# Causal attention in sets of two heads, a normalisation in another VectorE form, and a later second half of the first weight fusion

## The edit

Three things change. The normalisation becomes `scalar_tensor_tensor`, with the reciprocal root broadcast as a tensor. The second half of the first layer's fusion moves from the up-front part to the first step of the pipeline, behind its projections of q and k, and the token copies of the first two steps go from VectorE to ScalarE. The causal attention works in eight sets of two heads: a unit is two heads of an item, the second pass follows 19 units behind, the first three items of sets 0 and 1 are interleaved, rows of maxima are sent by set and ahead of the loads of groups 2 and 3, and the values of two heads are split in even and odd blocks of 32 columns, so that four blocks of output rows are still in use.

```diff
-                    dve.tensor_scalar(XHB[b % 2], XSB[b % 3], meanvar[:, b % 3, 0:1], rn[:, st % 2, 2 * HEADS:2 * HEADS + 1],
-                                      ALU.subtract, ALU.mult).then_inc(s["norm_f"], 1)
+                    dve.scalar_tensor_tensor(XHB[b % 2], XSB[b % 3], meanvar[:, b % 3, 0:1],
+                                             rn[:, st % 2, 2 * HEADS:2 * HEADS + 1].to_broadcast([P, P]),
+                                             ALU.subtract, ALU.mult).then_inc(s["norm_f"], 1)
...
             norm_tensor(pe, 1, lambda c: chunk(XS, c), "gated", lambda c: c + 1)
-            first_fuse(1)
...
                 if st + 3 < G:
                     project_qk(st)
+                if st == -3:
+                    first_fuse(1)
...
             for st in range(-3, LAST_STEP):
                 att_scalar(st)
+                if st == -3:
+                    first_fused(1)
+                if st < -1:
+                    for c in (2 * (st + 3), 2 * (st + 3) + 1):
+                        first_tokens(c)
...
             for st in range(-3, LAST_STEP):
                 att_vector(st)
-                if st < -1:
-                    for c in (2 * (st + 3), 2 * (st + 3) + 1):
-                        first_tokens(c)
                 chunk_vector(st)
...
-        TOTAL = NG * ITEMS
-        LAG = 16
...
+        SETS = HEADS // SH2
+        TOTAL = SETS * ITEMS
+        LAG = 19
+        SETS_IN_GROUP = GH // SH2
+        FIRST_OF = [(0, n) for n in range(3)] + [(1, n) for n in range(3)] \
+            + [(u, n) for u in range(2) for n in range(3, ITEMS)] + [(u, n) for u in range(2, SETS) for n in range(ITEMS)]
...
-            for g in range(1, NG):
-                if g >= 2:
-                    sp.wait_ge(s[f"stacks_in{g - 1}"], 16 * 2 * PARTS)
-                load_piece(sp, g, 0, NC, f"stacks_in{g}", [0, 1], [0])
+            load_piece(sp, 1, 0, NC, "stacks_in1", [0, 1], [0])
...
-            max_rows(0)
-            max_rows(1)
-            sp.wait_ge(s["pv2"], ITEMS)
+            for u in range(2):
+                max_rows(u)
+                sp.wait_ge(s[f"neg_rows{u}"], 16 * SH2)
+                load_piece(sp, u + 2, 0, NC, f"stacks_in{u + 2}", [0, 1, 2], [0, 1, 2])
+            max_rows(2)
+            group_over(0)
...
+                blocks = PTE[i % len(PTE)].rearrange("p x (b n) -> p x b n", n=HALF_BLOCK)
                 for kt, at, width in places(n)[0]:
-                    for h in range(GH):
-                        m = pe.matmul(PB[4][32 * h:32 * h + 9, columns(kt):OWN], VG[g][:, h, kt, :],
-                                      PTE[i % 3][:, h, at:at + width],
-                                      start=(n == 0), stop=(n == ITEMS - 1), skip_group_check=True)
+                    for y in range(2):
+                        lo = kt + (kt + y) % 2
+                        b0 = at // HALF_BLOCK + lo - kt
+                        for x in range(SH2):
+                            if lo < NT:
+                                rows = 32 * (2 * x + y)
+                                m = pe.matmul(PB[4][rows:rows + 9, 128 * h0 + lo // 2 * HALF_BLOCK:128 * h0 + OWN // 2],
+                                              VG[g][:, h0 + x, kt, :],
+                                              blocks[:, x, b0:at // HALF_BLOCK + NT - kt:2, :],
+                                              start=(n == 0), stop=(n == ITEMS - 1), skip_group_check=True)
                 m.then_inc(s["pv2"], 1)
...
             for at in range(TOTAL + LAG + 5):
                 i = at - LAG
                 if 0 <= i < TOTAL:
-                    second_scores(i, 0)
+                    second_scores(i)
                 if at < TOTAL:
-                    first_pass(at, 1)
-                if 0 <= i < TOTAL:
-                    second_scores(i, 1)
+                    first_pass(at)
                 if 1 <= i <= TOTAL:
                     second_values(i - 1)
```

More of the change, by code:

```diff
@@ L125, in build_program @@
         GH = 4
+        SH2 = 2
+        HALF_BLOCK = 32
         NG = HEADS // GH
@@ L137, in build_program @@
         mxw = sb("mxw", [P, 4 * DH])
[L138 to L145, removed]
+        mxp = mxw[:, 0:2 * SH2 * OB * OB].rearrange("p (u h q k) -> p u h q k", u=2, h=SH2, q=OB)
+        mxa = sb("mxa", [P, SH2 * OB])
+        nneg = sb("nneg", [P, SH2 * OB])
+        nhi = sb("nhi", [P, SH2 * OB], bf16)
+        nmid = sb("nmid", [P, SH2 * OB], bf16)
+        nparts = wA[:, 3, 0:PARTS * SH2 * OB].rearrange("p (h a n) -> p h a n", h=SH2, a=PARTS)
+        nrest = wA[:, 3, 64:64 + SH2 * OB]
+        nT = hh[0:PARTS * SH2 * OB, 4, 0:P].bitcast(bf16).rearrange("p (a n) -> p a n", a=2)
         o_inv = sb("o_inv", [P, 16])
@@ L158, in build_program @@
         XPICK = [SQ[:, x, :] for x in range(2)]
-        PTE = [V2, V3, hh[:, 0:4, :]]
+        PTE = [r[:, x:x + 2, :] for r in (V2, V3, hh[:, 0:4, :]) for x in (0, 2)]
         PAIR = [D01, D23, D67]
@@ L366, in build_program @@
         assert len(FIRST) == ITEMS
-        TOTAL = NG * ITEMS
-        LAG = 16
[L370 to L376, removed]
+        SETS = HEADS // SH2
[4 more added lines that the diff above has]
+            + [(u, n) for u in range(2) for n in range(3, ITEMS)] + [(u, n) for u in range(2, SETS) for n in range(ITEMS)]
+        assert len(FIRST_OF) == TOTAL
+        UNITS = [(kind, at) for at in range(TOTAL + LAG) for kind in ("S", "F")
+                 if (LAG <= at if kind == "S" else at < TOTAL)]
         UNIT_NO = {u: m for m, u in enumerate(UNITS)}
@@ L387, in released_by, with max_end, group_end, place_of @@
                 return None, 0
[L388 to L393, removed]
+            kind, at = UNITS[m]
+            return ("exp2", at - LAG + 1) if kind == "S" else ("max1", at + 1)
+        def max_end(at):
+            return FIRST_OF[at][0] if 0 <= at < TOTAL and FIRST_OF[at][1] == ITEMS - 1 else None
+        def group_end(i):
+            return i // (SETS_IN_GROUP * ITEMS) if 0 <= i < TOTAL and (i + 1) % (SETS_IN_GROUP * ITEMS) == 0 else None
+        def place_of(u, n):
+            return u, u // SETS_IN_GROUP, SH2 * (u % SETS_IN_GROUP), n
         NX = NE + 1
@@ L698, in _, with max_rows, group_over @@
             ones(NG - 1)
-            for g in range(1, NG):
-                if g >= 2:
-                    sp.wait_ge(s[f"stacks_in{g - 1}"], 16 * 2 * PARTS)
-                load_piece(sp, g, 0, NC, f"stacks_in{g}", [0, 1], [0])
-            def max_rows(g):
-                sp.wait_ge(s["neg_copied"], g + 1)
-                for h in range(GH):
-                    sp.dma_start(QST[g][KR:KEND, h * OWN:(h + 1) * OWN].rearrange("r (x n) -> r x n", n=P),
-                                 nT[h * PARTS * OB:(h + 1) * PARTS * OB, g % 2, :]).then_inc(s[f"neg_rows{g % 2}"], 16)
-            max_rows(0)
-            max_rows(1)
-            sp.wait_ge(s["pv2"], ITEMS)
+            load_piece(sp, 1, 0, NC, "stacks_in1", [0, 1], [0])
+            def max_rows(u):
+                g, h0 = place_of(u, 0)[1:3]
+                sp.wait_ge(s["neg_copied"], u + 1)
+                for x in range(SH2):
+                    h = h0 + x
+                    sp.dma_start(QST[g][KR:KEND, h * OWN:(h + 1) * OWN].rearrange("r (x n) -> r x n", n=P),
+                                 nT[x * PARTS * OB:(x + 1) * PARTS * OB, u % 2, :]).then_inc(s[f"neg_rows{u % 2}"], 16)
+            def group_over(g):
+                sp.wait_ge(s["pv2"], (g + 1) * SETS_IN_GROUP * ITEMS)
+            for u in range(2):
[4 more added lines that the diff above has]
+            group_over(0)
             sp.dma_start(EW1, t["ew1"].rearrange("e p n -> p e n")).then_inc(s["moew_in"], 16)
-            max_rows(2)
-            sp.wait_ge(s["pv2"], 2 * ITEMS)
+            for u in range(3, 5):
+                max_rows(u)
+            group_over(1)
             sp.dma_start(EW2, t["ew2"]).then_inc(s["moew_in"], 16)
-            max_rows(3)
-            sp.wait_ge(s["neg_turned"], NG)
+            for u in range(5, SETS):
+                max_rows(u)
+            sp.wait_ge(s["neg_turned"], SETS)
             sp.dma_start(bias2, t["bias2"]).then_inc(s["moew_in"], 16)
-            sp.wait_ge(s["pv2"], 3 * ITEMS)
+            group_over(2)
             sp.dma_start(SW1, t["sw1"]).then_inc(s["moew_in"], 16)
@@ L819, in keep_own, with split_max @@
                     pool.tensor_tensor(now, XPICK[0], so_far, ALU.add).then_inc(s["own_kept"], 1)
[L821 to L825, removed]
+            def split_max(u):
+                pool.wait_ge(s["max_all"], u + 1)
+                if u >= 1:
+                    pool.wait_ge(s["neg_turned"], u)
                 pool.tensor_scalar(nneg[:, :], mxa[:, :], -1.0, None, ALU.mult).then_inc(s["neg"], 1)
-                pool.wait_ge(s["neg"], g + 1)
+                pool.wait_ge(s["neg"], u + 1)
                 pool.tensor_copy(nhi[:, :], nneg[:, :]).then_inc(s["neg_split"], 1)
-                pool.wait_ge(s["neg_split"], 3 * g + 1)
```

(126 more changed lines are left out.)

14 lines of the change are left out of this document (5 added, 9 removed).

## The program it belongs to

```python
x = x + _L0_attn_ref(_layernorm(x, axis=-1), ...)
x = x + _L0_ffn_ref(_layernorm(x, axis=-1), ...)
x = x + _L1_attn_ref(_layernorm(x, axis=-1), ...)
x = x + _L1_ffn_ref(_layernorm(x, axis=-1), ...) 
...
# one of the six layers
x = attn_layer(shift_tokens(x), Wqkv[i], q_scale[i], k_scale[i], Wo[i]) + x
x = ffn_layer(shift_tokens(x), ln_g[i], ln_b[i], W1[i], b1[i], W2[i], b2[i]) + x
...
# ffn_layer
mu = x.mean(-1, keepdims=True)
var = ((x - mu) ** 2).mean(-1, keepdims=True)
xn = (x - mu) / jnp.sqrt(var + 1e-05) * g + bln
...
# causal attention
scores = jnp.einsum('bhcd,bhsd->bhcs', qi, k) * scale
scores = jnp.where(mask, scores, jnp.finfo(scores.dtype).min)
p = jax.nn.softmax(scores, axis=-1)
return (None, jnp.einsum('bhcs,bhsd->bhcd', p, v))
```

## The kernel as it stood

| | |
|---|---|
| time, median of 3 | 2009.2 us (2001.46 to 2014.65) |
| profiled execution, its own time | 1995.58 us |
| its span, slowest core | 1993.8 us |
| busy over the span: TensorE matmul / VectorE / ScalarE / GpSimd | 95% / 84% / 70% / 65% |
| chain that ended last | TensorE 65%, VectorE 14%, issue 8%, GpSimd 8%, DMA 3% |
| up-front part, pipeline, causal attention and experts | about 0 to 70, 70 to 1700, 1700 to 1994 us |

### One profiled run, no edit

The page is one execution under the profiler, slowest core; times in us unless marked ns, Lnnn a source line. Parts: engine busy times, 40 slices in busy tenths (PEclk is TensorE's granted clock), DMA queues, the critical chain, the costliest instruction groups (busy, mean ns, idle before and its releaser), DMA issues.

```text
span 1993.8 us, 65744 instructions; the slowest of 8 cores (1979.9 to 1993.8 us)
## 1 busy us (share of the span) xinstructions
PE 1889.1 (95%) x27710; PEld 1170.4 (59%) x27710; DVE 1666.6 (84%) x2285; ACT 1392.8 (70%) x2193; POOL 1292.0 (65%) x576
## 2 busy tenths in 40 slices
PE   7789999999999999999999999999999997769989
PEld 4455666666666666666666666666666655513444
DVE  5798999999989998999999999999999994476413
ACT  1356877777788888888888888878888776305643
POOL 1698777777777877778777777777887771101100
PEclk9899999999999999999999999999999999869989
DMA  3023343333433334433334333343333333251110
GB/s 103 8 70 85 84 112 73 74 84 76 123 77 78 83 78 101 102 82 77 92 84 120 77 76 88 76 124 77 72 78 77 75 70 70 62 118 43 54 44 6
DMA packets 101869, 157.12 MB, mean 79 GB/s; under 512 B 51309, under 2 KB 68406, under 8 KB 101182
## 3 DMA queue, kind: packets, MB, share of 16 engines
q1 hardware_dynamic: 99634, 150.55, 30.6%
q10 hardware_dynamic: 1944, 2.36, 0.6%
HBM read 44.37 MB, written 3.03 MB: 24 GB/s over the span
## 4 chain that ended last, share of the span: by engine, by line
PE 65%; DVE 14%; issue 8%; POOL 8%; DMA 3%; ACT 1%; SPq 1%; DVEq 0%; POOLq 0%; ACTq 0%
PE D L1639 13%; POOL rn L762 7%; PE D L1602 6%; PE D L1665 6%; PE D L1595 6%; PE D L1622 5%; PE D L1572 5%; PE D L1651 3%; PE D L1490 3%; DVE ss L1128 3%; DVE TOK L1245 3%; PE D L1503 3%; PE D L1539 2%; DVE XC L1241 2%; PE D L1807 2%
## 5 line engine op out<-in xcount | busy, mean ns | idle before, releaser
L762 POOL TENSOR_TENSOR rn<-ss,mhalf 128x33 f32<-128x33 f32 (+2 forms) x102 | 553.2, 5423 | 163.7 <-DVE ss L1130 152.4
L909 ACT ACTIVATE VBUF<-D 128x512 f32<-128x512 f32 x384 | 228.8, 597 | 268.2 <-PE D L1639 257.5
L1639 PE MATMUL D<-WB,XN 128*64 128x512 f32 x1536 | 375.3, 609 | 0.0
L861 ACT ACT_TABLE_LOAD x187 | 239.9, 1283 | 4.1 <-PEq L1982 0.7
L1245 DVE TENSOR_TENSOR TOK<-D,wA 128x1024 f32<-128x1024 f32 x192 | 232.6, 1211 | 0.0
L766 POOL TENSOR_TENSOR hh<-hh,rr 128x1024 f32<-128x1024 f32 x96 | 182.6, 1902 | 74.6 <-DVE rr L1183 74.4
L1128 DVE TENSOR_REDUCE ss<-TOK 128x32 f32<-128x2048 f32 x96 | 218.5, 2276 | 0.0
L770 POOL TENSOR_TENSOR XC<-XC,TOK 128x1024 f32<-128x1024 f32 x64 | 151.7, 2371 | 99.8 <-DVE TOK L1245 99.8
L1622 PEld LDWEIGHTS D<-kTb,qTb 64*32 64x32 f32 x12288 | 146.4, 105 | 89.2 <-issue 80.2
L1602 PE MATMUL D<-WB,XN 128*128 128x512 f32 x384 | 186.3, 608 | 8.0 <-DVE XL L1167 7.5
L1595 PE MATMUL D<-WB,XN 128*128 128x512 f32 x384 | 184.9, 604 | 5.6 <-DVE TOK L1245 4.8
(11 more groups left out here) (238 smaller groups left out, 3752.4 us busy)
## 6 DMA issues: line engine op xcount, KB each, us to landing
VBUF<-VBUF SPq DMA_DIRECT2D x756, 128.0 KB, 2.4
TAB<-tabs_dram SPq DMA_DIRECT2D x96, 128.0 KB, 2.4
FUSE<-watt_dram SPq DMA_DIRECT2D x24, 256.0 KB, 3.2
WB<-watt_dram SPq DMA_DIRECT2D x12, 512.0 KB, 4.4
hh<-XL SPq DMA_DIRECT2D x64, 32.0 KB
WB<-ew_dram SPq DMA_DIRECT2D x1, 2048.0 KB
VBUF<-ew_dram SPq DMA_DIRECT2D x1, 2048.0 KB
w<-W_dram SPq DMA_DIRECT2D x6, 341.0 KB, 4.5
```

What stands on the lines that cost most here:

```text
L762: pool.tensor_tensor(rn[:, st % 2, lo:hi], ss[:, st % 2, lo:hi], mhalf[:, lo:hi], ALU.pow).then_inc(s["powed"], 1)
L861: act.add_instruction(mybir.InstLoadActFuncSet(name=nc.get_next_instruction_name(), ins=[], outs=[], act_func_set_id=TABLE_SETS[name]))
L909: act.activation(VW[g % 2][:, x, b * CH:(b + 1) * CH], PB[6 + b], ACT.Copy).then_inc(s["v_copied"], 1)
L1639: m = pe.matmul(PB[6 + b][64 * h:64 * h + 64, :], blk_cols(XN, n, 0, 64 * x, 64), WVO[l % 2][:, h, 4 * b:4 * b + 4, :], start=True, stop=True)
```

## A guess before measuring

Different engines bind different stretches: TensorE mid-layers (about 16.4 us a step), a VectorE-GpSimd chain in the first layers and the last (17.03 us). 2009 - 25 (normalisation) - 14 (causal attention) - 4 (start) = 1966 us, range 1944 to 1988.

## On the chip

The edit saved 1.0% of the run time.

The changed kernel takes 1989.22 us (median of five) against 2009.7 us (median of five) for the kernel before: ratio 0.9895, 95% interval 0.986 to 0.993. The forecast was 1966 us, with 1944 to 1988 us as its range. The profiled execution took 1987.97 us, its slowest core 1986.1 us from the first to the last instruction.

A forecast was written before the change was run, and what follows sets the result against it.

The forecast's parts named there:

- the form of the normalisation: Window-attention layers: as scalar_tensor_tensor it runs beside GpSimd's multiplication; 1.66 us off a blocked step, about 0.9 us kept, 28 steps, 25 us.
- The causal attention: Sets of two heads remove the second pass's 7.68 us wait for rows of maxima and share the poorly filled beginning: 14 us.
- The values with twice the matmuls: Causal attention's value matmuls: twice as many at half the columns take about the same time.
- The slower end: Matmul count prices the values, 28 us more, and the normalisation is held up as before: about 2019 us; slower: chance 0.04.
- The start: Pipeline start: second up-front fusion (2.01 us) goes behind VectorE-bound work, two token copies per early step leave VectorE: 4 us.

## Looking back

### Why the prediction was wrong

**The cause of the gain.** The kernel got faster by 1.05%, and two of the three parts did it. The causal attention alone measured a ratio of 0.9936 to the kernel before (0.9902 to 0.9969), the later fusion with the copies on ScalarE alone 0.9965 (0.9948 to 0.9982), the new form of the normalisation alone 0.9992 (0.9974 to 1.001). The product is 0.9893, the whole change 0.9895.

**The step that failed: the form of the normalisation.** The forecast of 1966 us counted 25 us of gain on this step. It saw that VectorE's normalisation of 128x128 took 1.92 us instead of 0.26 us wherever it began together with GpSimd's multiplication of 1.90 us, and read rightly that the two exclude each other. It then held that scalar_tensor_tensor would run beside GpSimd, "as the tensor_tensor of VectorE do in this trace". In the changed kernel the new form takes 1.98 us beside the 1.90 us of GpSimd, in steps of 17.10 us, against 17.03 us before. The tensor_tensor that ran free in the kernel before were not like the new form. Those with both inputs in SBUF met GpSimd's `pow`, an instruction of 5.67 us on 33 columns, during which a 128x1024 tensor_tensor took its normal 1.21 us. Those that met the multiplication itself had one input in PSUM (D). The timeline of the slowest core, VectorE and then GpSimd:

```profile
1520.58 0.26 DVE L1189 TENSOR_SCALAR RK<-hh,meanvar,rn 128x128 f32<-128x128 f32 x1
1521.22 1.22 DVE L1241 TENSOR_TENSOR SQ<-D,wA 128x1024 f32<-128x1024 f32 x1 [0.38 <-issue]
...
1520.74 1.90 POOL L766 TENSOR_TENSOR hh<-hh,rr 128x1024 f32<-128x1024 f32 x1 [0.56 <-DVE rr L1183]
```

The tensor_tensor (L1241) runs within GpSimd's multiplication and takes 1.22 us. The new form reads two SBUF tensors. Beside GpSimd's elementwise operations the kernel before had such instructions held up too, at the start of the pipeline. Its timeline there, GpSimd and then VectorE:

```profile
99.25 2.37 POOL L772 TENSOR_TENSOR gl<-gl,TOK 128x1024 f32<-128x1024 f32 x1
101.57 0.73 POOL L784 TENSOR_TENSOR wA<-TAB,mxw 128x256 f32<-128x256 f32 x1
...
99.61 2.04 DVE L1130 TENSOR_SCALAR ss<-ss 128x32 f32<-128x32 f32 x1
101.57 1.82 DVE L1139 TENSOR_TENSOR XC<-XC,rn 128x1024 f32<-128x1024 f32 x1
```

A tensor_scalar of 32 columns (0.18 us elsewhere) lasts 2.04 us, until GpSimd's multiplication is over, and a tensor_tensor of 1.21 us lasts 1.82 us when it begins with one of 0.73 us. These rows stood in the trace of before and speak against the 25 us. Without them the sum is 2009 - 14 - 4 = 1991 us; measured were 1989.

The Trainium skill ("SBUF — State Buffer", section "SBUF: two separate sides") states that VectorE and GpSimd share a port pair under an exclusive lock, which VectorE wants for an instruction in a two-port mode or, against a GpSimd instruction that reads SBUF, for one with two SBUF inputs. By that rule the old form and the new one are both shut out, and the traces agree: 1.92 us and 1.98 us, and 1.22 us for the tensor_tensor with one input in PSUM. The Trainium skill also says there that the pair is held for the whole instruction; for GpSimd's `pow`, which reads two SBUF tensors, the trace differs, since a VectorE instruction with two SBUF inputs took 1.21 us within its 5.67 us, and the measurement decides.

**That the meeting is the cause** was shown by taking it away and nothing else: with one more wait in the changed kernel, so that GpSimd's multiplication starts behind the normalisation, every instance on the eight cores took 0.35 us at most, and the step of the last layer fell from 17.1 to 16.0 us. The time was 1975.5 us, 0.9863 of the kernel before (0.9843 to 0.9882); that interval overlaps with that of the change without the wait (0.986 to 0.993), so that the gain shows in the steps and the mean span and not yet in the time of the slowest core.

**The size of that term was that of one core.** The forecast counted 28 held-up steps on the profiled core and made 25 us of them. In the kernel before two cores of eight had 28 such steps and the other six had 9 or 12. In the changed kernel one core had 28, and it wasn't the slowest: its span was 1984.9 us, that of a core with 12 was 1986.1 us. What the steps cost is seen in the length of the pipeline, from its first to its last sum of squares in the profiled execution. It is 1545.5 to 1548.7 us on seven cores of the changed kernel (mean 1546.9) and 1557.2 us on the one with 28; with the extra wait it is 1530.7 to 1536.7 us (mean 1534.4). So about 12 us were to be had on a typical core and 23 us on a core with the long stretch. In the mean span of the cores, as summed from the runs of the parts, the wait gave about 9.5 us.

**The causal attention: right in kind, too large by the mean of the cores.** Forecast were 14 us: the wait for the rows of maxima goes, and the beginning, which TensorE fills poorly, is shared with second-pass work. The part alone lowered the mean span by 8.7 us and the time by 2001.68 x 0.0064 = 13 us (6 to 20). The wait fell from 7.68 to 2.02 us, and the second pass starts 30.8 instead of 49.6 us behind the first. Of these 18.8 us the maxima are 8.2 us earlier (their rows are ready 27.8 instead of 36.0 us after the first score), and the way from ready rows to scores is 10.6 us shorter (3.0 instead of 13.6 us). The beginning, up to the third group's first score, is not shorter (67.1 us as a mean of the cores, 66.6 before); the gain is that more of the second pass lies in it and 24.1 instead of 32.2 us of it are left behind the first pass. The whole attention takes 160.2 instead of 168.5 us as a mean of the cores, 8 us. What is not had: TensorE waits longer for the first pieces of keys and queries. The matmuls and weight loads of the first pass's scores wait 14.6 us on those DMA as a mean of the cores, against 10.0 us before. The smaller sets, their order and the earlier rows were changed together, so what each of them gives is not shown.

**The values with twice the matmuls** were forecast to cost the same, with the opposite as the way to a slower end. They cost more: 46.8 us of TensorE's time against 37.6 us, with the same columns in all. A matmul of 512 columns took 0.59 us, one of 256 columns 0.38 us and one of 32 columns 0.19 us, so that the number counts beside the columns. The time doesn't show it where TensorE had idle time to give: one group of four heads took 35.3 us in the steady part and 35.4 us before, while TensorE's busy time in it rose from 32.8 to 34.5 us. The slower end was forecast at 2019 us, for values priced by the count of matmuls and a new form that is held up as the old one. Both conditions were met, and the time was 1989 us: the 28 us that the forecast set for the values stand in no row of it, and in their place TensorE was busy for 9.2 us more.

**The start** was forecast at 4 us and gave 4.7 us of the mean span and a ratio of 0.9965, about 7 us (4 to 10). The first sum of squares moved from 77.9 to 74.4 us as a mean of the cores, which is 3.5 us of it.

### What to carry to other kernels

Before a form of instruction is changed to escape a wait on another engine, look in the trace for an instruction of the new form that already meets that engine's same operation, and whose inputs lie in the same memories: here a tensor_tensor ran free beside the multiplication because one input was in PSUM. If none runs free, move the meeting: a wait that makes the engine with slack start 0.5 us later gave back 1.1 us a step in the last layer. And count what a wait costs on several cores: here one or two of eight had 28 held-up steps and the others 9 or 12.

### What the runs showed of the hardware

Whether the normalisation is held up depends on which engine begins first. In a free step of the kernel before, GpSimd is done with `pow` and waits 0.56 us for VectorE's reciprocal, so that the normalisation begins 0.16 us ahead of GpSimd's multiplication and takes 0.26 us (1520.58 and 1520.74 us). In a held-up step the reciprocal is there already, both wait for the end of `pow`, and GpSimd begins 0.06 us ahead (1604.49 and 1604.55 us): the normalisation loses 1.7 us. Such steps come in runs. In one and the same execution of the kernel before the first 2 steps are held up on four cores, the first 5 on two and the first 21 on two (until 182, 234 and 505 us), and the 84th to 90th of the 96 on all eight; the changed kernel has the same three lengths and the same last run. That a late normalisation makes the next one late, and so keeps a run going, fits this but was not tested apart.

The start of the pipeline also showed TensorE's granted clock. Between 60 and 100 us it was 0.79 on all eight cores of the kernel before, a mean of stretches at 1.2 and at 2.4 GHz; TensorE waited 7.5 us of them for VectorE (core 1). With the fusion moved into that stretch and nothing else but the token copies changed it was 0.83 to 0.96; 0.83 also occurred on single cores without the move. The windows of that stretch, the kernel before (core 1) and then the run with the later fusion alone (core 0):

```profile
60.00:100.00 40.00, 30.83 (x154) 17.35 (x156) 31.10 (x32) 14.38 (x19) 29.33 (x15) 0.79 0.03 10
```

```profile
60.00:100.00 40.00, 29.07 (x256) 16.26 (x256) 33.19 (x28) 19.95 (x27) 32.31 (x14) 0.96 0.04 11
```

The columns are the busy us (and counts) of TensorE, its weight loads, VectorE, ScalarE and GpSimd, then the clock and the DMA share. TensorE has more instructions in the stretch (256 instead of 154) in less busy time. How much this gives of the 4.7 us by which the later fusion shortened the mean span was not measured apart.

The clock moved in the causal attention too. From the first score of the first pass to the first score of the third group its mean was 0.69 in the kernel before (65.7 us, TensorE busy for 49.0 us) and 0.78 in the changed kernel (69.6 us, busy for 58.8 us). A score matmul of 512 columns took up to 0.63 us there and 0.38 us in the later groups, where the clock was 1.00. In the first of these stretches of the changed kernel more work lies and the clock is higher; what the clock alone gives of the shorter attention was not measured.
